# A graph kernel's first layer: the rank product is read later in VectorE's turn, and a subtraction goes into TensorE's accumulator

## What was changed

VectorE reads the ranks behind the scan and the slots and just ahead of the averages, no longer ahead of the statistics. The own message is no longer computed by `messages`, whose product is now 128 columns wide instead of 256, and VectorE's subtraction is gone. Instead `turn_gains` accumulates two products in PSUM: the hidden rows of the own messages with the negative of W2, which is made once at the start, and the running maximum with the identity matrix. The waits on the gain become waits on the scan.

```diff
+        w2_less = sb("w2_less", [P, D])
...
-        gain = sb("gain", [P, 2, P])
...
                 def messages(st):
                     after(pe, "hide", st)
-                    after(pe, "gain", st, back=1)
-                    T.matmul(ps_m[:, 0:2 * P], w2[:, :], hid[:, st.slot(4), 3 * P:WIDTH], start=True, stop=True).then_inc(S["msge"], 1)
+                    after(pe, "scan", st, back=1)
+                    T.matmul(ps_m[:, 0:P], w2[:, :], hid[:, st.slot(4), 4 * P:WIDTH], start=True, stop=True).then_inc(S["msge"], 1)
 
                 def turn_gains(st):
-                    after(pe, "gain", st)
+                    after(pe, "scan", st)
                     after(pe, "gT", st, back=1)
-                    T.transpose(ps_g[:, 0:D], gain[:, st.slot(2), :], ident_f[:, :]).then_inc(S["scT"], 1)
+                    T.matmul(ps_g[:, 0:D], hid[:, st.slot(4), 3 * P:4 * P], w2_less[:, :], start=True, stop=False)
+                    T.matmul(ps_g[:, 0:D], runmax[:, st.slot(2), :], ident_f[:, :], start=False, stop=True).then_inc(S["scT"], 1)
...
+                link(V.tensor_scalar(w2_less[:, :], w2[:, :], -1.0, None, ALU.mult))
...
                 def run_maximum(st):
                     landed(v, d_rst, st)
                     after(v, "msge", st)
-                    after(v, "gain", st, back=2)
-                    V.tensor_tensor_scan(out=runmax[:, st.slot(2), :], data0=reset[:, st.slot(UN), :], data1=ps_m[:, P:2 * P],
+                    after(v, "scT", st, back=2)
+                    V.tensor_tensor_scan(out=runmax[:, st.slot(2), :], data0=reset[:, st.slot(UN), :], data1=ps_m[:, 0:P],
                                          initial=0.0, op0=ALU.add, op1=ALU.max).then_inc(S["scan"], 1)
-
-                def gains(st):
-                    after(v, "scan", st)
-                    after(v, "scT", st, back=2)
-                    V.tensor_tensor(gain[:, st.slot(2), :], runmax[:, st.slot(2), :], ps_m[:, 0:P], ALU.subtract).then_inc(S["gain"], 1)
...
                 fixed_loop(v, G, [(8, add_x), (4, scales, NEXT), (4, shifts, NEXT), (8, statistics1), (0, members, REST), (6, one_hot),
-                                  (1, read_ranks, REST), (3, statistics), (6, run_maximum), (0, entries, REST), (6, gains), (2, slots, REST),
+                                  (3, statistics), (6, run_maximum), (2, slots, REST), (0, entries, REST), (1, read_ranks, REST),
                                   (3, averages, NEXT)], SPAN)
```

More of the change, by code:

```diff
@@ L2029, in layer_max_sorted @@
         ps_m, ps_g, ps_x, ps_r = (ps(q) for q in ("m", "g", "x", "r"))
-        names = ("weights const prep bn mv std rs h hg tn hT hidep hide msge scan gain scT gT oh "
+        names = ("weights const prep bn mv std rs h hg tn hT hidep hide msge scan scT gT oh "
                  "xp x1 bn1 h1 q go").split()
@@ L2217, in _ @@
                 pe.wait_ge(S["const"], 7)
-                pe.wait_ge(S["prep"], 10 + 3 * TILES)
+                pe.wait_ge(S["prep"], 11 + 3 * TILES)
                 T.matmul(ps_r[:, 0:G], zero_b[:, :], zero_g[:, 0:G], start=True, stop=False, skip_group_check=True).then_inc(S["zero"], 1)
```

## What the kernel has to compute

```python
x_col = x[col]
feat = jnp.concatenate([x_col, x[row] - x_col], axis=-1)
h = jax.nn.relu(feat @ W1 + b1)
messages = h @ W2 + b2
out = jax.ops.segment_max(messages, col, num_segments=x.shape[0])
...
h = jnp.maximum(_layernorm(x, axis=-1), 0.0)
x = x + _L0_gnn_ref(h, edge_index, L0_gnn_W1, L0_gnn_b1, L0_gnn_W2, L0_gnn_b2)
```

## Baseline

| | |
|---|---|
| median of 3 timed runs | 3301.29 us (3296.66 to 3303.86) |
| the profiled execution's own time | 3298.16 us |
| its span in the trace | 3296.1 us |
| VectorE (DVE) busy | 2881.4 us, 87% |
| TensorE (PE) busy | 2732.0 us, 83% |
| GpSimd (POOL) busy | 2352.5 us, 71% |
| ScalarE (ACT) busy | 2148.4 us, 65% |
| 400 to 1200 us: longest wait on VectorE | the read of the ranks, for TensorE, 51.9 us in total |
| 400 to 1200 us: longest wait on ScalarE | the deviation, for VectorE's averages, 178.2 us in total |

### One profiled run, no edit

The page is one execution under the profiler, slowest core; times in us unless marked ns, Lnnn a source line. Parts: engine busy times, 40 slices in busy tenths (PEclk is TensorE's granted clock), DMA queues, the critical chain, the costliest instruction groups (busy, mean ns, idle before and its releaser), DMA issues. The chain is left out here.

```text
span 3296.1 us, 83072 instructions
## 1 busy us (share of the span) xinstructions
PE 2732.0 (83%) x17264; PEld 1794.9 (54%) x17264; DVE 2881.4 (87%) x11001; ACT 2148.4 (65%) x4706; POOL 2352.5 (71%) x2636
## 2 busy tenths in 40 slices
PE   1088788778877887878919999999999999999998
PEld 0066666666666666666715555555555555555554
DVE  8788888788878887888838999999999999999998
ACT  0077777777777777777906666666666666666665
POOL 1277777777777777777628777777777777777774
PEclk9999999999999999999959999999999999999999
DMA  0144444444444444444526656656666666565564
GB/s 22 42 119 144 137 144 139 133 138 143 139 135 139 141 141 132 141 138 144 163 58 164 169 168 165 166 164 167 167 167 164 164 166 167 166 166 164 163 168 124
DMA packets 551786, 473.08 MB, mean 144 GB/s; under 512 B 256018, under 2 KB 525089, under 8 KB 551432
## 3 DMA queue, kind: packets, MB, share of 16 engines
q1 hardware_dynamic: 493128, 365.94, 38.4%
q0 software_dynamic: 58304, 103.51, 11.7%
HBM read 313.07 MB, written 156.07 MB: 142 GB/s over the span
## 5 line engine op out<-in xcount | busy, mean ns | idle before, releaser
L2580 POOL DMA_INDIRECT s_rows<-h_dram,s_idx x1044 | 996.2, 954 | 293.1 <-issue 254.9
L2700 PE MATMUL sp_g<-s_wb,s_hT 128*128 128x512 f16 x2349 | 609.1, 379 | 0.0
L2135 POOL DMA_INDIRECT m_xg<-in_x_dram,m_lst x522 | 506.5, 970 | 134.8 <-issue 83.3
L2713 PE MATMUL sp_g<-s_proj,s_onehot 128*128 128x384 f16 x3132 | 594.1, 326 | 0.0
L2713 PEld LDWEIGHTS sp_g<-s_proj,s_onehot 128*128 128x128 f16 x3132 | 306.3, 98 | 172.0
L2688 PE MATMUL sp_p<-s_wq,s_dT 128*128 128x384 f16 x1566 | 344.7, 329 | 44.9 <-DVE s_proj L2823 19.0
L2160 POOL TENSOR_TENSOR m_q_rows<-m_x1s,m_h1s 128x384 f32<-128x384 f32 x261 | 259.6, 995 | 151.1 <-ACT m_h1s L2205 128.7
L2627 ACT ACTIVATE s_ru<-sp_g,s_unscale 128x768 f32<-128x768 f32 x261 | 235.3, 901 | 189.8 <-PE sp_g L2713 189.1
L2205 ACT ACTIVATE m_h1s<-m_x1s,m_nm,m_rs 128x128 f32<-128x128 f32 x783 | 328.0, 488 | 2.0 <-DVE m_nm L2358 2.0
L2182 ACT ACTIVATE m_h<-m_x,m_nm,m_rs 128x128 f32<-128x128 f32 x783 | 328.5, 493 | 0.9 <-DVE m_nm L2358 0.8
L2152 POOL DMA_INDIRECT lists_src<-m_entry,m_slot_i x248 | 256.8, 1036 | 59.3 <-issue 56.6
(11 more groups left out here) (283 smaller groups left out, 6699.8 us busy)
## 6 DMA issues: line engine op xcount, KB each, us to landing
m_x<-in_x_dram SPq DMA_DIRECT2D x261, 192.0 KB
h_dram<-m_h1s SPq DMA_DIRECT2D x261, 192.0 KB
q_dram<-m_q_rows SPq DMA_DIRECT2D x261, 192.0 KB
s_h_rows<-h_dram SPq DMA_DIRECT2D x261, 192.0 KB
s_q_rows<-q_dram SPq DMA_DIRECT2D x261, 192.0 KB
out_dram<-s_out_rows SPq DMA_DIRECT2D x261, 192.0 KB
s_erow<-lists_src SPq DMA_DIRECT2D x261, 128.0 KB
m_reset<-resets SPq DMA_DIRECT2D x261, 64.0 KB
```

The costliest lines, as they stand in the source:

```text
L2135: G_.indirect_dma_start(out=xg[:, st.slot(4), q, :], out_offset=None, in_=x[:, :], in_offset=bass.IndirectOffsetOnAxis(ap=lst[:, st.slot(U ...
L2580: G_.indirect_dma_start(out=rows[:, s4, q, :], out_offset=None, in_=h1_dram[0:G * GROUP, :], in_offset=bass.IndirectOffsetOnAxis(ap=idx[:, ...
L2700: T.matmul(bank[:, t, :], hT[:, st.slot(4), of, t * P:(t + 1) * P], wb[:, w, :], start=(q == 0), stop=False, skip_group_check=True)
L2713: mm = T.matmul(ps_g[s2][:, t, 0:H3], onehot[:, st.slot(4), k, t * P:(t + 1) * P], proj[:, s2, k, w, :], start=False, stop=(k == 1 and w = ...
```

## A guess before measuring

A ring through VectorE, ScalarE and TensorE, 5.63 us a turn, was the bound; of 0.67 us cut, 0.45 us was expected to remain under bounds near 5.05 and 5.1 us, 117 us over 261 turns: 3,185 us, range 3,140 to 3,245.

## On the chip

The edit saved 4.1% of the run time.

| | before | after |
|---|---|---|
| median of the timed runs | 3301.29 us | 3163.63 us (3162.91 to 3165.56, 3 runs) |
| span in the trace | 3296.1 us | 3160.8 us |
| turns between 400 and 1200 us | 139 | 153 |
| VectorE busy in these 800 us | 683.08 us | 752.82 us |
| GpSimd busy in these 800 us | 614.45 us | 674.97 us |

The ratio after to before is 0.9586, with a 95% interval of 0.9564 to 0.9608: 138 us less, 4.1%. The first layer has nearly all of it: its last gather by GpSimd starts at 1494.0 us, in the kernel before it started at 1628.1 us, 134 us later, and the spans differ by 135 us. The number of turns is the count of an instruction that runs once in each turn.

A forecast was written before the change was run, and what follows sets the result against it.

The forecast's parts named there:

- closed ring: First layer: a turn of 5.63 us repeats through VectorE, ScalarE and TensorE, from one read of the ranks to the next.
- near 5.1 us: First layer, GpSimd: its 4.42 us of work a turn with issue gaps of some 0.6 us, as a limit on the gain.
- The change cuts this ring twice: First layer: read moved behind the scan and subtraction taken off VectorE, together 0.67 us a turn if taken straight off.
- the wait ahead of the read: VectorE's wait for the ranks, 53.4 us in 139 turns (0.38 us each), goes as statistics run while TensorE works.
- The subtraction's 0.28 us: The subtraction, 39.6 us or 0.28 us a turn, leaves VectorE altogether and comes off the ring.
- closes at about 5.05 us: After the change the scan waits for the message product, behind the ranks in TensorE's order; this ring takes about 5.05 us.
- 0.45 us a turn, 117 us: Expected net gain in the first layer: 0.45 us a turn from 261 turns, about 117 us.
- TensorE's added products: TensorE gets some 0.4 us a turn more, about 0.2 us back from the halved message product; slack 1.2 us.
- the way to the other side: New products' four passes delay turning rows and results; TensorE's ring closes 0.1 us longer, 3,327 us; chance of slower 0.04.

## Looking back

### Why the prediction was right, and what it had wrong

The time fell by 138 us, to 3163.63 us; forecast were 117 us less, at 3185 us, with a range of 3140 to 3245 us.

- **Main cause.** Before, a turn of the first layer was a closed ring: VectorE's read of the ranks, statistics, scan, subtraction and averages, then ScalarE's gain rows, TensorE's results and ranks' product, and the read again, 5.63 us from read to read. The change made that ring no longer binding, and the turn fell to GpSimd's own sequence, 5.12 us from one sum of the carried rows to the next. The prediction named this ring and this next bound ("near 5.1 us"), and both hold; GpSimd's gaps came to 0.70 us, where it had put some 0.6. That it was the order and not VectorE's load is shown by the kernel in which only VectorE's order changed (the read late, the slots ahead of the subtraction): VectorE is busy 4.91 us a turn in it, as before the change, and it took 3169.73 us. That GpSimd is the bound now is shown by giving it an operation of 0.45 us more in a turn: 3279.28 us, 116 us more, 0.44 us for each of 261 turns.

- **"The change cuts this ring twice", summed to 0.67 us a turn.** The prediction added the wait ahead of the read (0.38 us) and the subtraction (0.28 us) and then took something off for the next bounds. The two cuts do not add up under GpSimd's bound: the late read alone took 3169.73 us, the subtraction alone moved to TensorE 3165.5 us, both together 3163.63 us. Each on its own reaches the bound. With GpSimd's sum of the carried rows cut to one of three tiles they took 3093.02, 3153.21 and 3047.93 us: the late read opens the ring, the subtraction only shortens it. GpSimd's shortened sequence, 4.60 us, still sets most turns of the last of these, so its lead of 45 us over the late read is probably less than what the subtraction is worth there.

- **The subtraction's 0.28 us.** The prediction sized the subtraction by its own duration, and this term was mis-sized. In the closed ring it was worth twice that: between the scan's end and the averages' start lay 0.61 us before and 0.03 us with the subtraction alone moved, because its start behind the scan and the gap that followed it came off as well. Behind the late read, with the slots between scan and subtraction, it was worth less: 0.22 us of that stretch.

- **The ring that "closes at about 5.05 us".** After the change the scan waits for the message product, which TensorE makes behind the ranks, and the prediction took this for a second ring of about 5.05 us, without showing the working. This step failed. The scan waited for the message product only 5.8 us in 153 turns, and with GpSimd's sum shortened the whole change ran 168 turns in 800 us, 4.76 us each, under the supposed 5.05 us. It did no harm, since GpSimd's 5.1 us was the higher of the two bounds.

- **0.45 us a turn, 117 us.** The prediction's figure for what is left of the 0.67 us under the bounds of 5.05 and 5.1 us. It is too small by its own numbers: from the steady turn of 5.63 us down to 5.1 us are 0.53 us, or 138 us in 261 turns. Measured were 5.76 us before (800 us in 139 turns, long turns included) and 5.23 us after (800 us in 153), 0.53 us as well. The discount down to 0.45 us had no row behind it, and the forecast was 21 us short for that reason.

- **TensorE's added products.** The forecast was about 0.2 us more a turn, within TensorE's slack. TensorE's busy time went from 4.58 to 4.69 us a turn (717.33 us in 153), and the way to the other side, a longer ring through TensorE, did not come about.

### What to carry to other kernels

Where no engine is fully busy and the turns repeat, follow the ring of waits until it comes back to its first instruction, and then add up the sequence of every other engine with the small gaps between its instructions: the longest of these, not the wait removed, says how far the turn can fall. Two cuts in one ring are not to be added until the next bound is known, and a part that seems to bring nothing beside the other may only be hidden under that bound; lower the bound once, if only by leaving work out, to see what each is worth. After lowering it, look whether the same sequence is still the bound: then the difference need not be the whole worth. An operation in the middle of such a ring is worth what its leaving takes off the time from the end of its predecessor to the start of its successor, and not its own duration; that depends on whether independent work stands beside it.

### What the runs showed of the hardware that was not expected

VectorE's operation for the shifts (the mean times the scale, negated) reads two small tiles and writes 128 x 8 numbers. It took 0.17 us before; after the change it takes 0.65 us on the mean, because it now runs beside GpSimd's sum of the carried rows, and ends when the sum does.

The kernel after, timeline:

```profile
800.63 1.00 POOL L2160 TENSOR_TENSOR m_q_rows<-m_x1s,m_h1s 128x384 f32<-128x384 f32 x1
...
800.94 0.73 DVE L2360 SCALAR_TENSOR_TENSOR m_nm<-m_mv,m_rs 128x8 f32<-128x8 f32 x1
```

The sum ends at 801.63 us and the shifts at 801.67 us; in the next turn the ends are 806.79 and 806.82 us. Of the 153 shifts between 400 and 1200 us, 140 start while the sum runs and end 0.03 to 0.05 us after it; in the kernel before it was 3 of 139. With the sum cut to one tile of three and the subtraction alone moved, hardly any shifts run beside the sum, and they take 171 ns again. The Trainium skill has a rule for this (SBUF — State Buffer, section "Who interferes with whom"): a VectorE instruction with two inputs in SBUF contends with a GpSimd instruction that reads SBUF, and the one that comes later waits for the whole of the other. The trace agrees: the shifts start later than the sum and do not end before it, 0.65 us against 0.17 us.

The hold-up costs nothing here, since GpSimd is the bound: with the read moved late and the subtraction left on VectorE the shifts are shorter, 0.39 us, and the kernel is no faster, 3169.73 us. So a busy VectorE can be one that stands still: its busy time of 4.92 us a turn hid the 0.28 us that had left it.
